# Sorted tiles fetched by SyncE at register addresses, scatter and store behind a turn's last add, five buffer sets for the closing rounds

**Profile.** How to read it: one execution, slowest core, us unless ns; L and a number is a source line. 1 busy time by engine, 2 the same in 40 slices (tenths; PEclk the granted TensorE clock), 3 DMA queues, 4 the chain that set the end, 5 groups by cost and what they waited for, 6 DMA issues and landing times. The chain is left out here.

```text
span 3275.7 us, 40753 instructions
## 1 busy us (share of the span) xinstructions
PE 2267.8 (69%) x10524; PEld 1447.8 (44%) x10524; DVE 2526.1 (77%) x4007; ACT 1802.4 (55%) x3206; POOL 1802.2 (55%) x1483
## 2 busy tenths in 40 slices
PE   6886868768586867758686786858688685764233
PEld 3544444535444444534444453444445354442222
DVE  3268887887988788888878888798878879788631
ACT  1566664746466564646666564656657464665210
POOL 1046464756557374655736474664647465474825
PEclk7777878887788887878888878778788877776666
DMA  2000000101001010100101010100101010010111
GB/s 99 16 7 4 13 25 13 36 12 42 12 19 36 13 42 14 48 13 19 36 13 42 20 42 14 45 15 8 46 16 42 14 39 7 13 33 11 34 56 38
DMA packets 31814, 87.05 MB, mean 27 GB/s; under 512 B 8970, under 2 KB 13774, under 8 KB 31504
## 3 DMA queue, kind: packets, MB, share of 16 engines
q0 software_dynamic: 17152, 51.82, 5.0%
q1 hardware_dynamic: 14480, 33.56, 3.2%
HBM read 75.66 MB, written 19.01 MB: 29 GB/s over the span
## 5 line engine op out<-in xcount | busy, mean ns | idle before, releaser
L1835 POOL TENSOR_TENSOR ysum<-ysum,h_ring 128x512 f32<-128x512 f32 x896 | 1162.3, 1297 | 502.2 <-DVE h_ring L1159 441.7
L1159 DVE TENSOR_TENSOR_SCAN h_ring<-a_ring,bank 128x512 f32<-128x512 f32 x1024 | 1179.2, 1201 | 160.8 <-POOL ysum L1835 125.0
L1594 ACT ACTIVATE a_ring<-soft,decay 128x510 f32<-128x510 f32 x1024 | 673.0, 713 | 186.5 <-DVE h_ring L1159 186.2
L600 PE MATMUL bank<-spare,w_cn_w 128*128 128x256 f32 x768 | 271.9, 505 | 356.5 <-ACT spare L1526 349.3
L1782 POOL TENSOR_TENSOR soft<-xc,soft 128x512 f32<-128x512 f32 x64 | 81.0, 1277 | 583.3 <-ACT soft L1572 583.3
L600 PEld LDWEIGHTS bank<-spare,w_cn_w 128*128 128x128 f32 x768 | 172.1, 248 | 443.8 <-ACT spare L1526 362.4
L600 PE MATMUL bank<-x3T,w_winT 128*128 128x512 f32 x512 | 282.0, 685 | 32.5 <-ACT x3T L491 24.1
L1071 DVE TENSOR_REDUCE smax<-bank 128x4 f32<-128x480 f32 x256 | 156.4, 653 | 143.8 <-PE bank L600 143.8
L470 ACT ACTIVATE ln_logv<-ln_mv,eps 128x4 f32<-128x4 f32 x100 | 29.5, 295 | 423.2 <-DVE ln_mv L463 380.5
L600 PE MATMUL bank<-qT,kmask 32*120 32x256 f32 x1024 | 214.6, 512 | 43.1 <-ACT spare L1493 33.3
L600 PE MATMUL bank<-x12T,w_cn_w 128*128 128x256 f32 x768 | 210.9, 431 | 35.7 <-DVE x12T L1115 20.2
(11 more groups left out here) (218 smaller groups left out, 4475.2 us busy)
## 6 DMA issues: line engine op xcount, KB each, us to landing
x0T<-in_xT SPq DMA_DIRECT2D x16, 512.0 KB, 3.3
x<-in_x SPq DMA_DIRECT2D x16, 512.0 KB, 3.3
ctxT<-in_ctxT SPq DMA_DIRECT2D x16, 240.0 KB, 2.6
ctxTb<-in_ctxT SPq DMA_DIRECT2D x16, 240.0 KB, 2.7
ctxb<-in_ctx SPq DMA_DIRECT2D x16, 240.0 KB, 3.1
out<-x,sorted_rows POOLq DMA_INDIRECT x72, 2.4
w_winT<-in_winT SPq DMA_DIRECT2D x1, 1024.0 KB, 6.7
sorted_x<-x45rows,slot POOLq DMA_INDIRECT x64, 2.5
```

The costliest lines, as they stand in the source:

```text
L600: return pe.matmul(o, l, r, start=start, stop=stop)
L1159: scanned.then(v.tensor_tensor_scan(h_ring[:, k % HRING, :], a_ring[:, k % RING, :, :].rearrange("p b s -> p (b s)"), xc2, 0.0, ALU.mult, ...
L1594: a.activation(a_ring[:, k % RING, :, 1:S], delta[:, c, :].rearrange("p (b s) -> p b s", b=NB)[:, :, 1:S], ACT.Exp, scale=decay[:, k:k + 1 ...
L1835: p.tensor_tensor(out=total, in0=first, in1=h_ring[:, k % HRING, :], op=ALU.add)\
```

**Old kernel.**

| what | value |
|---|---|
| median of 3 runs | 3276.08 us (3275.86 to 3276.09) |
| profiled execution, its own time | 3277.52 us |
| its span, first to last instruction | 3275.7 us |
| busy: DVE, PE, POOL, ACT | 2526.1, 2267.8, 1802.2, 1802.4 us |
| mean granted TensorE clock | 0.788 |
| DMA, mean over the span | 27 GB/s |

**Reference program.**

```python
def step(h, inp):                      # 512 channels x 16 states
    a_t, bx_t, c_t = inp
    h = a_t * h + bx_t[..., None]
    y = c_t * jnp.sum(h, axis=-1)
    return (h, y)
...
logits = xt @ router_w + router_b
probs = jax.nn.softmax(logits, axis=-1)
gate = jnp.max(probs, axis=-1)
idx = jnp.argmax(probs, axis=-1)
out_all = jnp.einsum('th,ehd->ted', xt, expert_w) + expert_b[None, :, :]
e_out = jnp.take_along_axis(out_all, idx[:, None, None], axis=1)[:, 0, :]
y = gate[:, None] * e_out
```

**Modification.**

**Who fetches.** POOL's `gather` is gone. SP fetches each of the four sorted tiles and the four weight tiles as a plain transfer whose address comes from a register: `value_load` reads one number of `index` out of SBUF into a register, and `dma_start` uses it. A slot with no tile reads a region of its own (`NOWHERE`) that is written once at the start, so the row indices and their bounds are gone. SP does this as the last step of its turn.

**When.** The experts' part of a group runs one turn later: a turn now also has `e` = b - 1, whose tiles were planned and scattered in the turn before. On POOL `scatter(b)` and `store(sorted0, e)` stand behind the last add. DVE waits for the older scatter ahead of `ln4_apply`, and for the older tiles ahead of `plan_turn`; PE's waits are put to `e`. One more turn is written out (2), the loop has 12 iterations, and turn 17 now has the experts of group 14.

**The closing rounds.** Five buffer sets, four of them laid over tiles that are free by then, are fetched by SP in a row, behind eight copies inside DRAM that pad the regions' ends; nothing waits for a store any more. PE turns the tiles of set r + 2 behind the experts of round r, and DVE applies the norm of round r - 1 behind the sums of round r.

```diff
+            def fetch_weights(k, index_, j0):
+                for j in range(NT):
+                    e = sp.value_load(index_[0:1, 1, j0 + j:j0 + j + 1], min_val=0, max_val=(EXPERTS - 1) * P)
+                    sp.dma_start(k.weights[j], ins["expert_w"][bass.ds(e, P), :]).then_inc(k.weights_ready.sem, 16)
+
+            def fetch_rows(k, index_, j0):
+                for j in range(NT):
+                    row_ = sp.value_load(index_[0:1, 0, j0 + j:j0 + j + 1], min_val=0, max_val=NOWHERE + (NT - 1) * P)
+                    sp.dma_start(k.rows[j].bitcast(I32), sorted_x[bass.ds(row_, P), :]).then_inc(k.rows_ready.sem, 16)
+
+            def fetch(b):
+
+                sp.wait_ge(plan_ready.sem, plan_ready.at(b, 1))
+                sp.sem_inc(held.sem, 1)
+                if b != 0:
+                    sp.wait_ge(sorted0.stored.sem, sorted0.stored.at(b, 0))
+                    sp.sem_inc(held.sem, 1)
+                fetch_weights(sorted0, index, 0)
+                sp.wait_ge(scattered.sem, scattered.at(b, scattered.per))
+                sp.sem_inc(held.sem, 1)
+                fetch_rows(sorted0, index, 0)
+
+            def fetch_tail():
+
+                sp.wait_ge(plan_ready.sem, plan_ready.at(G - 1, 1))
+                sp.wait_ge(sorted0.stored.sem, sorted0.stored.at(G - 1, 0))
+                for e in range(EXPERTS):
+                    row_ = sp.value_load(tail_fill[0:1, e:e + 1], min_val=0, max_val=NOWHERE - P)
+                    sp.dma_start(sorted_x[bass.ds(row_, P), :], sorted_x[NOWHERE:NOWHERE + P, :])\
+                        .then_inc(padded.sem, 16)
+                for r, (k, q) in enumerate(tail_sets):
+                    fetch_weights(k, tail_index, r * NT)
+                    if r == 0:
+                        sp.wait_ge(scattered.sem, scattered.at(G - 1, scattered.per))
+                        sp.wait_ge(padded.sem, padded.at(0, padded.per))
+                    fetch_rows(k, tail_index, r * NT)
...
+            def steady(b, x, xT):
+
+                x_free(x)
+                load_x(next_of(x))
+                back_free(b)
+                load_back(next_of(b))
+                xT_free(xT)
+                load_xT(next_of(xT))
+                keys_free(xT)
+                load_keys(next_of(xT))
+                fetch(b)
...
-                if b is not None and m is not None:
-                    sorted_turn(sorted0, b, MB)
+                if e is not None:
+                    pe.wait_ge(place_ready.sem, place_ready.at(b, 1))
+                    sorted_turn(sorted0, e, MB)
...
-            for r in range(TAIL // NT):
-                k, q = tail_round(r)
+            for r, (k, q) in enumerate(tail_sets[0:2]):
+                sorted_turn(k, q, TAIL_TURN[r])
+            for r, (k, q) in enumerate(tail_sets):
                 if r > 1:
-                    sorted_turn(k, q, TURN if r % 2 else MB)
+                    past, at = tail_sets[r - 2]
+                    pe.wait_ge(past.n.sum_ready.sem, past.n.sum_ready.at(at, 2))
                 sorted_experts(k, q, TAIL_OUT[r % 2])
+                if r + 2 < ROUNDS:
+                    pe.wait_ge(k.xT_ready.sem, k.xT_ready.at(q, DC))
+                    sorted_turn(*tail_sets[r + 2], TAIL_TURN[r % 2])
...
                 if b is not None:
                     ln4_sum(b)
+                    if e is not None:
+                        v.wait_ge(scattered.sem, scattered.at(e, scattered.per))
+                        v.sem_inc(held.sem, 1)
                     ln4_apply(b)
...
                 if b is not None and m is not None:
+                    if e is not None:
+                        v.wait_ge(sorted0.rows_ready.sem, sorted0.rows_ready.at(e, sorted0.rows_ready.per))
+                        v.sem_inc(held.sem, 1)
                     plan_turn(b)
...
-            for r in range(TAIL // NT):
-                k, q = tail_round(r)
+            for r, (k, q) in enumerate(tail_sets):
                 sorted_add(k, q, TAIL_OUT[r % 2])
-                if r == 1:
-                    norm_apply(v, n6, G - 1)
                 if r:
-                    norm_apply(v, k.n, q)
+                    past, at = tail_sets[r - 1]
+                    norm_apply(v, past.n, at)
+            norm_apply(v, k.n, q)
...
-                        if b is not None:
-                            if k == SCATTER_AFTER:
-                                scatter(b)
-                            elif k == GATHER_AFTER:
-                                gather(sorted0, b, b, index, 0)
-                            elif k == STORE_AFTER:
-                                store(sorted0, b)
...
                 if m is not None:
-                    add_states(m, b)
-                    if b is not None:
-                        p.wait_ge(sorted0.stored.sem, sorted0.stored.at(b, sorted0.stored.per))
+                    add_states(m)
+                if b is not None:
+                    scatter(b)
+                if e is not None:
+                    store(sorted0, e)
```

More of the change, by code:

```diff
@@ L43 @@
 EXPERTS = 8
-REGION = B * S
+REGION = B * S + P
 BIG = 1 << 20
@@ L49 @@
 TAIL = 20
-SCATTER_AFTER, GATHER_AFTER, STORE_AFTER = 20, 24, 53
+NOWHERE = EXPERTS * REGION
 RFS = 256
@@ L590, in _ @@
             load_back(G - 3)
+            fetch(G - 4)
             back_free(G - 3)
             load_back(G - 2)
+            fetch(G - 3)
             back_free(G - 2)
             load_back(G - 1)
+            fetch(G - 2)
+            fetch_tail()
         @block.tensor
@@ L882, in cycle, with turn @@
                             glob(f, 3)
-            def turn(f, m, b, nxt):
+            def turn(f, m, b, nxt, e):
                 if m is not None:
@@ L961, in turn @@
                     values(nxt, f)
-                if b is not None and m is not None:
-                    sorted_experts(sorted0, b, MB)
+                if e is not None:
+                    sorted_experts(sorted0, e, MB)
                 if f is not None:
@@ L1285, in plan @@
                                                 op=ALU.mult))
-                plan_chain.then(v.scalar_tensor_tensor(out=done[:, :], in0=taken[:, :], scalar=float(P), in1=done[:, :],
+                plan_chain.then(v.scalar_tensor_tensor(out=done[:, 0:EXPERTS], in0=taken[:, 0:EXPERTS], scalar=float(P),
+                                                       in1=done[:, 0:EXPERTS],
                                                        op0=ALU.mult, op1=ALU.add))
@@ L1390, in turn_ @@
                 states(m, 42)
-                if b is not None and m is not None:
-                    sorted_add(sorted0, b, MB)
+                if e is not None:
+                    sorted_add(sorted0, e, MB)
                 states(m, 44)
@@ L1397, in turn_ @@
                 states(m, 52)
-                if b is not None and m is not None:
-                    norm_apply(v, n6, b)
+                if e is not None:
+                    norm_apply(v, n6, e)
                 if nxt is not None:
@@ L1414, in turn_ @@
                     norm_apply(v, n3, f)
-                if b is not None and m is not None:
-                    v.wait_ge(scattered.sem, scattered.at(b, scattered.per))
-                    v.sem_inc(held.sem, 1)
-                    v.wait_ge(sorted0.stored.sem, sorted0.stored.at(b, sorted0.stored.per))
-                    v.sem_inc(held.sem, 1)
             scanned.n = None
@@ L1704, in turn_ @@
                     cycle(f, 0)
-                if b is not None and m is not None:
-                    sorted_copy(sorted0, b, MB)
+                if e is not None:
+                    sorted_copy(sorted0, e, MB)
                 if f is not None:
@@ L1714, in turn_ @@
                     nat()
-                if b is not None and m is not None:
-                    norm_rstd(a, n6, b)
+                if e is not None:
+                    norm_rstd(a, n6, e)
                 decays(m, STEPS)
```

247 lines of the change are left out of this document (124 added, 123 removed).

**Predicted.** DVE was taken to lose time in each turn to POOL's DMA issues, by waits and slow rotations. Gains of 123 (turns), 20 (turn 16) and 9 (closing) made 152 us, so 3124 us; range 3085 to 3207.

**Outcome.** Faster: a run takes 5.7% less time than it did.

| what | before | after |
|---|---|---|
| median of 4 runs each on one chip | 3276.09 us (3275.86 to 3277.77) | 3088.30 us (3087.80 to 3088.68) |
| profiled execution's span | 3275.7 us | 3086.4 us |
| busy: DVE, PE, POOL, ACT | 2526.1, 2267.8, 1802.2, 1802.4 us | 2403.0, 2232.2, 1631.1, 1790.4 us |
| mean granted TensorE clock | 0.788 | 0.806 |

The changed kernel is faster: ratio 0.9426, 95% interval 0.9409 to 0.9442. It saves 187.8 us where 152 were forecast; 3088 lies in the range of 3085 to 3207, 3 us above its lower end, and outside the forecast's own range of 3105 to 3150.

The account below looks back on a forecast made before the run.

Parts of the forecast that it names:

- a cheap register load: Closing: SP's fetches follow each other by 0.73 us, not 1.3, so PE is the pace; 3102 us, chance 0.14.
- no bar by ACT: First half of a turn: ACT's cycle starts earlier than thought; 12 us a turn, 45 more in all, 3079 us, chance 0.05.
- turns 2 to 15: 14 turns, with gather and store out of POOL's pass, gain 8.8 us each (bounds 2.9 and 12): 123 us.
- turn 16, last plan to last multiplication: Drain turn, where DVE waits on POOL throughout: 20.5 us of issues taken off POOL, 20 us gained, at least 14.
- closing, from there to the end: Turn 17 and closing rounds: SP's 48 fetches in series at 1.3 us each set the pace; 9 us gained.
- Both halves: A turn: first half gains 5.0 us (no gather before the third chunk), second half 4.0 (no store before the last rotations).
- ACT's square bounds the first half: Third chunk's scans need ACT's square, so they start at 1759.7 in place of 1764.73: 5.0 us, bounds 1.6 to 7.3.
- Rival 4: ACT no bar in a turn's first half, if its cycle starts earlier: 12 us a turn, 3079 us, chance 0.05.
- signs of being wrong: Profile after, closing: PE waiting at each closing round for rows with SP in between would show the prediction wrong.
- What was costed at nothing: Turn's end: scatter and stores hidden in POOL's 29.64 us of idle time, and the new waits of DVE and PE: 0 us.
- The rule of the Trainium skill: Turn's end: DVE's norms might make the four scatters 5.6 us late; some 0.6 us a turn, 8 in all, 3132 us.

Follow-up runs that it names:

- gather_back: Changed kernel plus eight indirect DMAs on POOL behind add 24, into a tile nothing reads or waits for: 3179.94 us, ratio 0.9703.

**Why the prediction was right, and where it was not.**

The change made the kernel faster in the way the prediction said, and the time fell in the range; the sum was 36 us short. That 3088 is still inside is partly luck: no term of the sum gives the range's lower end of 3085, and the rivals nearest to the measured time, a cheap register load (3102) and no bar by ACT (3079), did not come true. By its terms, in us of the profiled executions:

| term | forecast | measured | from |
|---|---|---|---|
| up to the first plan | 0 | 1.8 | 404.8 and 402.9 |
| turns 2 to 15 | 123 | 143.0 | turns' length |
| turn 16, last plan to last multiplication | 20 | 19.9 | 85.5 and 65.6 |
| closing, from there to the end | 9 | 24.6 | 167.8 and 143.2 |
| sum | 152 | 189.3 | spans 3275.7 and 3086.4 |

The last multiplication of the kernel before, which the last two rows need:

```profile
3107.93 1.26 POOL L1847 TENSOR_TENSOR ysum<-ysum,res 128x512 f32<-128x512 f32 x1
```

**A turn.** That POOL's eight issues in the middle of the pass and four near its end cost DVE twice, as a wait and as slow rotations, is shown: each run that puts them back brings back the wait and the slow rotations in its half, and idle adds alone slow the rotations. The sizes, as means of DVE's turns 3 to 14 in the two traces, in us:

| stretch | before | after | gain | forecast |
|---|---|---|---|---|
| 25th scan to the third chunk | 24.73 | 19.88 | 4.85 | 5.0 |
| fourth chunk's scans | 26.95 | 24.87 | 2.08 | 4.0 with the next |
| last cycle's rotations | 8.99 | 6.94 | 2.05 | |
| from there to the last statistic of `ln4_sum` | 9.15 | 11.05 | -1.90 | 0 |
| `ln4_apply` to the next turn's first scan | 31.86 | 29.34 | 2.52 | 0 |

The other stretches differ by 0.2 at most, so a turn gained 9.6 where the sum had 8.8. Both halves came out as forecast, and the two runs return them in the same stretches, 4.8 and 4.05. (The turn shown above is an exception in the first: 20.90 from 1660.74 to 1681.64, with the longest wait for `couple`; eleven of the twelve take 19.8 to 19.9.)

What the sum did not have are the last two rows. The first is a wait that the profile puts down to nothing it can show; over some 12 turns:

```profile
DVE ln_stats L1187 <- issue: 16.3, 11, 1.6
```

```profile
DVE ln_stats L1275 <- issue: 33.0, 20, 2.4
```

It stands at the start of DVE's loop body. The kernel before has one gap a turn there, of 1.4 to 1.6 us ahead of the first statistic; the kernel after has one of 1.0 to 1.4 and another of 1.9 to 2.4 ahead of the second, so it pays again what the last rotations gained. The second gap is there too in the run that moves the store and in the one that moves the scatter, so the place of neither alone is its cause; the cause stays open. In the other row 1.5 us a turn are DVE's wait for ACT's `xpad` ahead of the convolutions (19.7 us before, 1.9 after, in the same views), and the rest is near what the waits for PE named below gave.

That ACT's square bounds the first half was right as a place (DVE waits 2.80 us for it) and incomplete as a reason: with the square moved ahead nothing was won. Rival 4 (12 a turn, 3.2 more) could not have come by ACT's square alone; with the second cycle moved as well a turn won 1.6.

**Counting the turns.** The 14 turns were taken as equal, and they are not: of the 20 us by which 143.0 lies above 123, turn 2 has 7.6, turn 15 has 2.6 (171.8 and 160.4 us from plan to plan), and the twelve between them have 0.8 each. The second plan of either kernel:

```profile
593.86 0.17 DVE L1300 TENSOR_TENSOR index<-start,w_places 128x8 uint32<-128x8 f32 x1
```

```profile
575.64 0.17 DVE L1389 TENSOR_TENSOR index<-start,w_places 128x8 uint32<-128x8 f32 x1
```

From the first plan to it 189.1 us before and 172.7 after: 16.4 less, 7.6 more than the 8.8 of the sum. In the kernel after, turn 2 has no older group's experts, whose sums, statistics and norm cost DVE 4.8 us or more in the other turns (1.63 + 1.39 + 0.38 at 1692.12 to 1695.5, and a norm of 1.4). Before, that work stood in turns 2 to 16; now in 3 to 17, and turn 17 had room for it. The prediction moved that work into turn 17 and did not take it out of turn 2. That reading is from the rows; no run left out that work in another turn.

**Turn 16** came out as forecast, and by the term that the prediction named: from the last plan to the last multiplication the idle gather puts back 10.2 us, the store 4.9 and the scatter 4.6, 19.7 together.

**The closing** missed by more than its own size: 24.6 in place of 9. Its start was right: SP's first pad stands 22.1 us behind the places, where the prediction put 22.1. The fetch was mis-sized: 1.30 taken, 1.15 measured over the 48, so 7.0. PE's last two rounds were mis-sized: 8.4 + 5.5 = 13.9 taken, 11.1 measured, so 2.8. The granted clock tells why; the columns are those of the earlier trace rows, the first row the last round before, the second the last two rounds after:

```profile
3248.40:3257.00 8.60, 8.41 (x24) 6.59 (x24) 0.98 (x3) 0.00 (x0) 1.04 (x2) 0.64 0.01 0
```

```profile
3055.20:3068.30 13.10, 13.02 (x56) 11.27 (x56) 6.42 (x22) 1.88 (x5) 4.88 (x6) 0.87 0.09 35
```

Before, PE had idled 7.90 us ahead of the round and ran it at 0.64 of the full 2.4 GHz, so part of it at the lower level of 1.2 GHz; after, its idle gap was 3.1 us and the mean 0.87. What stands behind the last store was taken as it was before, 10.4; it is 5.3 now, since the drain told of in the last section is shorter; so 5.1. The three make 14.9 of the 15.6. From the first pad to the end it was 88.2 us, where the prediction looked for 105. One of its signs of being wrong is there: PE waits for rows ahead of each of the last four rounds (7.09, 1.03, 2.87 and 3.14 us). It was no sign against the sum, which has SP as the pace at 1.3 us a fetch.

**What was costed at nothing.** The scatter and the store at the turn's end have no wait of DVE behind them in the steady turns (1754.10); in the drain turn `ln4_apply` waited 1.25 us for the scatter, which the prediction had put at nothing. The rule of the Trainium skill that spoke against this place ("SBUF — State Buffer", "Who interferes with whom": indirect DMAs of GpSimd held up by DVE) would have shown in the pitch of the eight issues: from 1739.94 to 1749.07 it is 1.30 us, beside two norms of DVE, against 1.28 for the last stores (3076.02 to 3081.12), when DVE is done. No such hold-up is in this trace; in which mode the norms ran no run shows. That the scatter's place is free was nearly right: the run with the scatter back inside won 10 to 17 us in the turns and lost 5.6 behind the last plan.

**Open.** What the second gap ahead of `ln4_sum`'s statistics is. What PE's clock is worth in a turn: DVE's waits for PE ahead of `smax` went from 98.1 to 85.4 us over some 12 turns at a granted clock of 0.788 and 0.806, which would be 1.1 a turn, but no run changed the clock by itself. Nor was it tried to leave out the experts' work of one turn.

**What to carry to other kernels.**

A DMA that an engine issues between its own work can cost twice: the wait of whoever needs the next result, and, when the backlog is then worked off without a pause, a slower neighbour; both can be priced by putting idle instructions there. Behind a wait that a change removes stands the next one: here the square, then the second cycle, and only with both moved did a turn get shorter. Compare stretches of a turn by their means over all turns, and all stretches of it, since what one gained another gave back. When work is shifted by a turn, count the first and the last turn by themselves, and price a long series of transfers by its pitch, since 48 steps turn 0.15 us into 7.

**What the runs showed of the hardware.**

A DVE multiplication or addition of 128x256 with two inputs in SBUF takes 0.42 us beside an idle POOL or beside POOL's DMA issues (rows 1739.98 and 1739.94), and 1.37 to 1.50 us beside POOL's additions.

The program's last instruction on POOL is a drain, which the profile's views don't count. The trace's records of it (start, us):

```
before       3267.59  7.91   304 indirect DMAs on POOL in the whole run
after        3083.50  2.69   144
gather_back  3176.5   3.67   256, of which 112 of 64 bytes a row
```

It stands at the end of the span in full, and 5.2 of the 189.3 us between the two spans are the drain's. It is longer where more indirect DMAs were issued, but not in proportion; what it is made of stays open.
